# One regular step order for an eight-batch residual kernel, with the key sums ahead of the pooled rows and the table subtraction behind batch 0

## The diff under test

The written-out orders of TensorE, VectorE and ScalarE give way to one loop each, with flags for what a step still contains. On TensorE, `l0(b + 2)` now stands in step b, behind `adapter_down`; `key_sum_rows(b - 1)` stands ahead of `pool(b - 2)`, and the wait for the pooled rows' readers moves from the key sums to the whole of `pool`. On VectorE, the row sums precede the score bias, the bottleneck bias follows the normalised probabilities, and `x1(b + 2)` stands ahead of the block maxima. On ScalarE, the scores' tanh precedes the layer norm's output. The subtraction of the table's rows moves from VectorE's beginning behind batch 0's maxima. The addition behind the block maxima becomes two operations of one column, and one product has its operands swapped. The identity and the inverse row sums keep their place in SBUF. In the opening, the ids are loaded first on ScalarE's queue and `x` of batch 1 before batch 0's `w2`, and all but one of the ids are read from SBUF rather than from DRAM.

```diff
-            i0 = rows_of(ids, 0, 0, 2, w0.shape[0], SP_ENGINE)
-            load_w0(0, i0[0])
-            load_w0(1, i0[1])
+            first = sp.value_load(ids[0:1, 0:1], min_val=0, max_val=w0.shape[0] - 1)
+            load_w0(0, first)
             sp.wait_ge(ids_in, 16)
+            second = sp.value_load(ids_sb[0:1, 1:2], min_val=0, max_val=w0.shape[0] - 1)
+            load_w0(1, second)
...
             def key_sum_rows(b):
                 pe.wait_ge(ekey_ready, all_of(b))
-                if b > 0:
-                    pe.wait_ge(x3fm_ready, TB * CH * (b - 1) + TB)
+                if b > 1:
+                    pe.wait_ge(x3fm_ready, all_of(b - 2, TB * CH))
...
                 pe.wait_ge(rowsum_ready, all_of(b, TB))
+                if b > 0:
+                    pe.wait_ge(x3fm_ready, all_of(b - 1, TB * CH))
                 for m in range(CH):
-                    if m == 1 and b > 0:
-                        pe.wait_ge(x3fm_ready, all_of(b - 1, TB * CH))
...
-            for b in range(4, BATCHES):
-                token_block(b, 0)
-                adapter_up(b - 3)
-                pool(b - 2)
-                token_block(b, 1)
-                adapter_down(b - 2)
-                key_sum_rows(b - 1)
-                if b == 4:
-                    l0(7)
...
+            for b in range(LAST + 3):
+                A, B, C, D = b < BATCHES, 0 <= b - 1 < BATCHES, 0 <= b - 2 < BATCHES, 0 <= b - 3
+                if A:
+                    token_block(b, 0)
+                if D:
+                    adapter_up(b - 3)
+                if B:
+                    key_sum_rows(b - 1)
+                if C:
+                    pool(b - 2)
+                if A:
+                    token_block(b, 1)
+                if C:
+                    adapter_down(b - 2)
+                if b + 2 < BATCHES:
+                    l0(b + 2)
+                if B:
+                    transpose_probs(b - 1)
+                if C and b < LAST:
+                    x3_to_tm(b - 2)
+                if A:
+                    score_rows(b)
+                if C and b >= LAST:
+                    x3_to_tm(b - 2)
             adapter_up(LAST)
...
-                nc.vector.tensor_tensor(nbmax_o[b][:, :], nbmax[b][:, :], mask_b[b][:, FLAG:FLAG + TB], ALU.add).then_inc(nbmax_o_ready, 1)
+                for j in range(TB):
+                    nc.vector.tensor_scalar(nbmax_o[b][:, j:j + 1], nbmax[b][:, j:j + 1], mask_b[b][:, FLAG + j:FLAG + j + 1], None,
+                                            ALU.add).then_inc(nbmax_o_ready, 1)
...
-            dve.wait_ge(rows_in, 16)
-            nc.vector.tensor_tensor(table[:, DIM:2 * DIM], table[:, DIM:2 * DIM], table[:, 2 * DIM:3 * DIM], ALU.subtract).then_inc(table_ready, 1)
...
+            for b in range(LAST + 3):
+                A, B, C, D = b < BATCHES, 0 <= b - 1 < BATCHES, 0 <= b - 2 < BATCHES, 0 <= b - 3
+                if D:
+                    y_stats(b - 3)
+                    y_mean_var(b - 3)
+                    y_var_eps(b - 3)
+                if C:
+                    x3_half(b - 2, 0)
+                    x3_half(b - 2, 1)
+                if B:
+                    row_sums(b - 1)
+                    row_sums_inverse(b - 1)
+                if D:
+                    y_shift(b - 3)
+                if B:
+                    row_denominators(b - 1)
+                    normalise_weights(b - 1)
+                if A:
+                    score_bias(b)
+                if B:
+                    normalise_probs(b - 1, 0)
+                    normalise_probs(b - 1, 1)
+                if C:
+                    bottleneck_bias(b - 2)
+                if A:
+                    score_sums(b, 0)
+                    score_sums(b, 1)
+                    if b + 2 < BATCHES:
+                        x1(b + 2)
+                    block_maxima(b)
+                    row_maxima(b, 0)
+                    row_maxima(b, 1)
+                if b == 0:
+                    bias_rows()
...
+            act.dma_start(ids_sb[:, :], ids).then_inc(ids_in, 16)
             load_x(0)
-            act.dma_start(ids_sb[:, :], ids).then_inc(ids_in, 16)
-            i2 = rows_of(ids, 2, 0, 3, w2.shape[0], ACT_ENGINE)
-            load_w2(0, i2[0])
             load_x(1)
+            act.wait_ge(ids_in, 16)
+            first = act.value_load(ids_sb[0:1, 2 * BATCHES:2 * BATCHES + 1], min_val=0, max_val=w2.shape[0] - 1)
+            load_w2(0, first)
...
+                if A:
+                    score_tanh(b)
+                if D:
+                    y_normalise(b - 3)
+                if C:
+                    bottleneck_relu(b - 2)
+                if A:
+                    copy_v(b)
+                if B:
+                    copy_probs(b - 1)
+                if C:
+                    copy_x3(b - 2)
```

More of the change, by code:

```diff
@@ L234, in store @@
                 sp.dma_start(out[b, :, :, :], out_tm[b][:, :, :]).then_inc(stored[b % 3], 16)
-            i0 = rows_of(ids, 0, 0, 2, w0.shape[0], SP_ENGINE)
-            load_w0(0, i0[0])
-            load_w0(1, i0[1])
+            first = sp.value_load(ids[0:1, 0:1], min_val=0, max_val=w0.shape[0] - 1)
+            load_w0(0, first)
             sp.wait_ge(ids_in, 16)
+            second = sp.value_load(ids_sb[0:1, 1:2], min_val=0, max_val=w0.shape[0] - 1)
+            load_w0(1, second)
+            i0 = (first, second)
             i0 += rows_of(ids_sb, 0, 2, 5, w0.shape[0], SP_ENGINE)
@@ L288, in l0 @@
                 pe.wait_ge(w0_in[b], 16)
-                if b > 2:
+                if b > 1:
                     pe.wait_ge(x1_ready, all_of(b - 1, CH))
-                elif b == 2:
-                    pe.wait_ge(x1_ready, all_of(0, CH))
                 for m in range(CH):
@@ L379, in _ @@
             l0(1)
[L380 to L409, removed]
-            for b in range(4, BATCHES):
-                token_block(b, 0)
-                adapter_up(b - 3)
-                pool(b - 2)
-                token_block(b, 1)
-                adapter_down(b - 2)
-                key_sum_rows(b - 1)
-                if b == 4:
-                    l0(7)
-                if b < LAST:
+            for b in range(LAST + 3):
[17 more added lines that the diff above has]
+                if C and b < LAST:
@@ L420, in _ @@
                     x3_to_tm(b - 2)
-                    transpose_probs(b - 1)
+                if A:
                     score_rows(b)
-                else:
-                    score_rows(b)
+                if C and b >= LAST:
                     x3_to_tm(b - 2)
[L426 to L436, removed]
             adapter_up(LAST)
@@ L461, in block_maxima @@
                 dve.wait_ge(nbmax_ready, all_of(b))
-                nc.vector.tensor_tensor(nbmax_o[b][:, :], nbmax[b][:, :], mask_b[b][:, FLAG:FLAG + TB], ALU.add).then_inc(nbmax_o_ready, 1)
+                for j in range(TB):
+                    nc.vector.tensor_scalar(nbmax_o[b][:, j:j + 1], nbmax[b][:, j:j + 1], mask_b[b][:, FLAG + j:FLAG + j + 1], None,
+                                            ALU.add).then_inc(nbmax_o_ready, 1)
             def row_maxima(b, j):
                 if j == 0:
-                    dve.wait_ge(nbmax_o_ready, all_of(b))
+                    dve.wait_ge(nbmax_o_ready, all_of(b, TB))
                 nc.vector.tensor_tensor_reduce(nmasked[b][:, j, :], scores[:, j * P:(j + 1) * P], mask_b[b][:, 0:P],
@@ L488, in normalise_weights @@
                 dve.wait_ge(rdenom_ready, all_of(b))
-                nc.vector.tensor_tensor(wother_n[b][:, :], wother[b][:, :], rdenom[b][:, :], ALU.mult).then_inc(wothern_ready, 1)
+                nc.vector.tensor_tensor(wother_n[b][:, :], rdenom[b][:, :], wother[b][:, :], ALU.mult).then_inc(wothern_ready, 1)
             def normalise_probs(b, j):
@@ L522, in y_shift, with bias_rows @@
                 nc.vector.scalar_tensor_tensor(nmean[b][:, :], meanvar[b][:, :, 0], -1.0, rstd[b][:, :], ALU.mult, ALU.mult).then_inc(nmean_ready, 1)
+            def bias_rows():
+                dve.wait_ge(rows_in, 16)
+                nc.vector.tensor_tensor(table[:, DIM:2 * DIM], table[:, DIM:2 * DIM], table[:, 2 * DIM:3 * DIM], ALU.subtract).then_inc(table_ready, 1)
             dve.wait_ge(counts_ready, 1)
@@ L709, in _ @@
+            load_w2(0, first)
             act.dma_start(b1_sb[:, :], b1.to_broadcast([P, ATT])).then_inc(b1_in, 16)
             act.dma_start(v_sb[:, :], v.to_broadcast([P, ATT])).then_inc(v_in, 16)
-            load_w2(1, i2[1])
+            i2 = rows_of(ids_sb, 2, 1, 3, w2.shape[0], ACT_ENGINE)
+            load_w2(1, i2[0])
             load_x(2)
             act.dma_start(table[:, :], rows).then_inc(rows_in, 16)
-            load_w2(2, i2[2])
+            load_w2(2, i2[1])
             act.wait_ge(ident_ready, 1)
@@ L716, in _ @@
             nc.scalar.activation(table_warm[:, :], ones[:, 0:1], ACT.Exp)
[L718 to L724, removed]
-            copy_v(1)
-            key_exps(1)
```

(65 more changed lines are left out.)

## What the kernel has to compute

```python
x = x + (x @ W0[cat] + b0[cat])                      # layer 0
h = tanh(x @ W1 + b1); s = h @ v                     # layer 1: one score per token
p = softmax(where(mask[kind], s[None, :], -1e30))    # 256 x 256, kinds: prefix, postfix, all but self
x = x + (p @ x) / count(mask)
x = x + (x @ W2[subject].T + b2[subject])            # layer 2
z = relu(x @ Wd[prof] + bd[prof])                    # layer 3: bottleneck of 128, then layer norm
y = x + z @ Wu[prof] + bu[prof]
x = x + layernorm(y) * g[prof] + b[prof]
```

## Baseline

| | |
|---|---|
| median of 3 runs | 110.52 us (109.98 to 111.37) |
| the profiled execution's own time | 110.18 us |
| its span in the trace | 108.5 us |
| TensorE matmul busy | 79.7 us (73%), 364 matmuls |
| VectorE busy | 63.8 us (59%) |
| GpSimd busy | 49.0 us (45%) |
| ScalarE busy | 45.3 us (42%) |
| bytes moved by DMA | 13.34 MB |
| chain that ended last, by engine | TensorE 49%, VectorE 26%, DMA 7% |

### Profiler output for the unedited kernel

One profiled execution on the slowest core, in us unless ns is written; L12 is line 12 of the kernel. 1 busy time (PEld: TensorE's weight loads), 2 busy tenths in 40 slices (PEclk: granted clock), 3 DMA queues, 4 the chain that ended last, 5 costly groups with the idle time before them and its releaser, 6 DMA issues.

```text
span 108.5 us, 1566 instructions
## 1 busy us (share of the span) xinstructions
PE 79.7 (73%) x364; PEld 61.1 (56%) x364; DVE 63.8 (59%) x253; ACT 45.3 (42%) x136; POOL 49.0 (45%) x103
## 2 busy tenths in 40 slices
PE   4983507999999998799979749838980977296600
PEld 4761305687788787587857538527850855183400
DVE  0000024047969499979897778795579556827081
ACT  0004000037465359364567637626561595216400
POOL 7113056510000761955863745585048146903970
PEclk9999985589999999999999999995899599859975
DMA  3285999898999920020020020002000200110022
GB/s 71 76 266 168 377 397 395 268 285 263 290 408 397 386 82 0 0 97 0 0 103 0 0 88 9 0 3 97 0 0 0 97 6 0 52 45 0 0 97 97
DMA packets 7386, 13.34 MB, mean 123 GB/s; under 512 B 1090, under 2 KB 1346, under 8 KB 7378
## 3 DMA queue, kind: packets, MB, share of 16 engines
q1 hardware_dynamic: 6208, 11.38, 29.7%
q10 hardware_dynamic: 1170, 1.86, 5.4%
HBM read 11.13 MB, written 2.11 MB: 122 GB/s over the span
## 4 chain that ended last, share of the span: by engine, by line
PE 49%; DVE 26%; DMA 7%; ACTq 6%; POOL 4%; issue 4%; ACT 1%; POOLq 1%; DVEq 1%
PE ps_v L306 18%; PE ps_y L370 7%; DVE prob_n L492 7%; DMA table<-rows_dram 7%; PE ps_sd L353 6%; PE ps_l L295 5%; PE ps_p L343 4%; DVE wother_n L489 4%; PE ps_t L332 3%; DVE rdenom L485 3%; ACTq L209 3%; DVE x_fm L498 3%; DVE stats L509 2%; PE ps_sd L315 2%; DVE rowsum L476 2%
## 5 line engine op out<-in xcount | busy, mean ns | idle before, releaser
L306 PE MATMUL ps_v<-wt_sb,x_fm 128*128 128x320 f32 x64 | 23.0, 492 | 4.5 <-DVE x_fm L444 4.5
L832 POOL TENSOR_TENSOR x3c<-x_tm,gc_sb 128x256 f32<-128x256 f32 x16 | 11.3, 729 | 19.4 <-ACT x_tm L690 19.4
L306 PEld LDWEIGHTS ps_v<-wt_sb,x_fm 128*128 128x128 f32 x64 | 12.7, 217 | 8.7 <-issue 6.4
L295 PE MATMUL ps_l<-x_fm,w_sb 128*128 128x256 f32 x56 | 14.1, 395 | 0.8 <-DMA w_sb<-w_dram 0.4
L841 POOL TENSOR_TENSOR scaled<-n_tm,gc_sb 128x256 f32<-128x256 f32 x14 | 9.9, 724 | 7.8 <-ACT n_tm L695 7.8
L509 DVE BATCH_NORM_STATS2 stats<-ps_y 128x6 f32<-128x256 f32 x16 | 6.1, 423 | 10.9 <-PE ps_y L370 10.9
L295 PEld LDWEIGHTS ps_l<-x_fm,w_sb 128*128 128x128 f32 x56 | 10.7, 199 | 2.8 <-issue 1.6
L836 POOL TENSOR_TENSOR rstd<-veps,half_neg 128x2 f32<-128x2 f32 x8 | 5.6, 702 | 14.7 <-DVE veps L518 14.7
L353 PE MATMUL ps_sd<-x_fm,wt_sb 128*128 128x257 f32 x32 | 9.0, 403 | 2.0 <-DVE x_fm L498 2.0
L370 PE MATMUL ps_y<-wt_sb,z_fm 128*128 128x256 f32 x32 | 9.8, 434 | 0.8 <-ACT x_tm L690 0.8
L847 POOL TENSOR_TENSOR out_tm<-scaled,x3c 128x256 f32<-128x256 f32 x14 | 9.9, 729 | 0.0
(11 more groups left out here) (63 smaller groups left out, 130.2 us busy)
## 6 DMA issues: line engine op xcount, KB each, us to landing
wt_sb<-w_dram SPq DMA_DIRECT2D x8, 257.5 KB, 7.3
w_sb<-w_dram SPq DMA_DIRECT2D x8, 257.0 KB, 5.8
gc_sb<-table_dram SPq DMA_DIRECT2D x8, 256.0 KB, 7.8
out_dram<-out_tm SPq DMA_DIRECT2D x7, 256.0 KB, 2.0
wt_sb<-w_dram SPq DMA_DIRECT2D x5, 321.0 KB, 6.1
x_fm<-xT_dram SPq DMA_DIRECT2D x5, 256.0 KB, 6.4
wt_sb<-w_dram ACTq DMA_DIRECT2D x3, 321.0 KB, 7.6
x_fm<-xT_dram ACTq DMA_DIRECT2D x3, 256.0 KB, 4.8
```

The costliest lines, as they stand in the source:

```text
L295: mm = nc.tensor.matmul(l0_bank[b][:, m * SEQ:(m + 1) * SEQ], w0_sb[b][:, k * DIM + m * P:k * DIM + (m + 1) * P], x0_fm[b][:, k, :], start ...
L306: mm = nc.tensor.matmul(ps_v[:, s * 512:s * 512 + V_COLS], x1_fm[b][:, k, s * P:(s + 1) * P], wt_sb[b][:, k * V_COLS:(k + 1) * V_COLS], st ...
L832: nc.gpsimd.tensor_tensor(x3c[b][:, s, :], x3_tm[b][:, s, :], gc_sb[b][:, DIM:2 * DIM], ALU.add).then_inc(x3c_ready, 1)
```

## A guess before measuring

It took the opening to wait for a table transfer and TensorE to be busy 28.25 of the next 29.3 us. Sum: 110.5 - 4.5 (opening) - 4 x 0.1 (later steps) + 0.2 = about 105.8 us, range 103.2 to 108.8.

## Measured

New time over old: 0.819, so faster.

The changed kernel takes 90.91 us (median of 4 runs, 90.53 to 92.31), against 110.94 us (109.98 to 111.38) for the kernel before, timed beside it. The ratio is 0.819, with a 95% interval of 0.811 to 0.828. That is 20 us, more than four times the forecast gain.

The account below looks back on a forecast made before the run.

Parts of the forecast that it names:

- Each later step: Four steps from batch 4 on, 9.20 us before: early key sums close a gap before the row sums; 0 to 0.3 us gained each.
- The score bias inside the chain and the late bottleneck bias: In the later steps: score bias lengthens the chain, bottleneck bias holds back the next scores, leaving 0 to 0.3 us gain each.
- The tail: The stretch from batch 7's token blocks to the end: taken as nearly unchanged.
- Moving the table subtraction: Opening: VectorE no longer waits for the table before batch 0, so token blocks start earlier than 16.83; about 4.5 us removed.
- Batches 0 to 3: The 29.3 us up to batch 4: one layer 0 fewer (about 2 us), 2 to 4 us new TensorE waits; about as long.

## Afterwards

### Why the prediction was wrong

The forecast was 105.8 us (103.2 to 108.8), faster; it took 90.91 us. The direction held and the size failed by a factor of four. The main cause of the measured outcome is the new order inside a step. It takes VectorE's chain from row sums to normalised probabilities out of two waits at once: one for the key sums, which no longer stand behind the adapter's product, and one for GpSimd's output work (the multiplication and addition that finish an earlier batch's layer norm), which now starts behind the chain. With both put back into the changed kernel it took 107.46 us instead of 90.91, 16.6 us more; with only the key sums put back 101.25, with only the output's order put back 102.27. Either wait alone loses about half of the 20 us. In the profiled executions the time behind the opening is 91.67 us before, 77.60 us after, and 94.56 us with both put back. So the two parts account for all of the 14.1 us gained there; the opening gives the other 5.5 us.

- **Each later step was forecast to gain 0 to 0.3 us.** This step failed, and it held most of the error: from batch 4's token blocks to the end the gain was 10.2 us (61.78 to 51.59), where the forecast had 0.4 us. It counted the gap for the key sums and two biases, and left the durations on VectorE's chain as they were (0.58 and 0.65 us for products of 128x2 elements, 0.62 us on average for the normalised probabilities). They were in large part waiting: the same operations take 0.16, 0.16 and 0.34 us when GpSimd is not at work. The trace of before held the sign of it: two batches' weights' products took 161 ns, the other six 645 to 653 ns, at equal shape. That the change delays GpSimd's output (by the layer norm's shift behind the row sums and its output behind the tanh) was in the diff, and was not followed to the engine it disturbs. The three steps from batch 4 gained 4.44 us, 1.48 each, although they hold one layer 0 more than before.
- **The mechanism** is a wait of VectorE for GpSimd. With the early output, the normalised probabilities had a mean of 656 ns; with their identity read from PSUM, at unchanged GpSimd work, 335 ns, and the kernel went from 102.27 to 94.39 us. The Trainium skill, page "SBUF — State Buffer", section "Who interferes with whom", states that a VectorE instruction with two SBUF inputs contends with a GpSimd instruction that reads SBUF, and one with at most one SBUF input does not, outside VectorE's two-port modes. The trace agrees on both sides: 656 against 335 ns.
- **The score bias inside the chain and the late bottleneck bias were to hold back the next scores and take most of the gain of the early key sums.** Not so in the steps that keep the chain short. The early key sums save 1.0 us per step (VectorE idled 1.01 us for them with the key sums put back). The score bias costs 0.2 us of the chain in batch 6's step. In the steps of batches 3 to 5 neither costs anything: a layer 0 gives TensorE work until the chain is done, 7.93 us without a gap. In batch 7's step the scores did wait 0.75 us for the adapter's bottleneck, but that stood behind the layer norm's output on ScalarE (ended at 67.74), not behind its bias (ready at 67.07). Neither bias was put back by itself.
- **The tail was taken as nearly unchanged.** It gained 5.75 us from batch 7's token blocks on. Part of that is the clock: 0.80 granted before, 0.95 after, with 19.64 and 16.54 us of matmul time for the same 86 matmuls. How much of these 3.1 us lay on the path that sets the end was not separated from the shorter chain.
- **Moving the table subtraction was to give 4.5 us.** The opening gained 5.5 us, but with the subtraction put back alone the token blocks started only 2.0 us later, and the kernel lost 1.4 us (92.03 against 90.64). The other 3.5 us of the opening are what is left for the order of the loads, which the forecast put at nothing: the table was issued earlier and had landed by 11.86 us, so its wait was mostly gone already. That the whole came near 4.5 us is luck in part.
- **Batches 0 to 3 were to take about as long, with 2 to 4 us of new waits.** They took 26.01 instead of 29.89 us. The waits did not appear: TensorE idled 0.93 us (26.01 - 25.08), and 1.02 us before. The matmul time fell by 3.8 us, about 2 us of it by one layer 0 fewer in the stretch and the rest at a clock of 1.00 instead of 0.91. Just ahead of the stretch TensorE had idled 4.47 us before; with the subtraction put back it idled 2.92 us there, and the clock behind was 0.94.

Two things stay open. With both parts put back the last stretch took 3.1 us more than in the kernel before (36.89 against 33.81, at a clock of 0.73 against 0.80), so some of the other reorderings may cost time where the waits remain; and neither they nor the reordered loads were run one by one.

### What to carry to other kernels

Before using a row's duration as a price, compare its shortest with its median: an operation of 128x2 elements that takes 160 ns twice and 650 ns otherwise is waiting, and the engine at work at that moment is the suspect. In a software pipeline of several engines, move the output work of a helper engine out of the window of the critical chain, or take one operand of the chain's operations from PSUM; either removed the wait here. A step saved on the chain can pay twice: with one or both of the waits put back, TensorE's clock in the last stretch was 0.73 to 0.85, and 0.95 without them.

### What the runs showed of the hardware

What decided a wait was whether GpSimd's instruction had started first. A weights' product that started at 51.56, 0.01 us behind GpSimd's multiplication, took 0.74 us and ended with it; in the kernel with the identity in PSUM, one that started in the same 10 ns as GpSimd's (51.38) took 0.16 us, and one that started 0.10 us later (59.41 against 59.31) took 0.65 us. In the kernel before, a product of the same shape that started 0.46 us behind GpSimd's (52.58 against 52.12) took 0.28 us: it waited for the rest.

TensorE's clock made small gaps expensive. With the layer norm's output early, batch 6's step held waits of 0.87 and 1.05 us on TensorE, and just behind it the same four matmuls of a token block took almost twice as long (timeline):

```profile
58.17 1.24 PE L306 MATMUL ps_v<-wt_sb,x_fm 128*128 128x320 f32 x4
...
64.08 2.34 PE L306 MATMUL ps_v<-wt_sb,x_fm 128*128 128x320 f32 x4
```

That is full level (2.4 GHz, a granted clock of 1.00) and half level (1.2 GHz, 0.50 from 64.08 to 66.30). The clock then rose again and fell again in the next step (0.50 from 74.00 to 80.00). Waits of this length do not always bring it down: the changed kernel was granted 1.00 from 60.84 to 78.00, where TensorE waited 0.93 us for VectorE and 0.75 and 0.77 us for ScalarE. Which waits bring the fall is not shown here. With the output early, batches 4 to 6 took 2.8 us more (26.33 against 23.53) and what is behind them 8.5 us more (36.52 against 28.06). Of the 8.5 us, 6.75 us are longer matmul time (23.29 against 16.54); how much of that lay on the path was not separated.
